# Softmax denominators of four of eight heads summed by VectorE instead of by ScalarE's exponentials

### What is the reference?

```python
h = tok(x, W)                                  # 32 x 512 x 64
h = h + attn(layernorm(h))
h = h + ffn(layernorm(h), edge_index)          # graph attention gate, top 2 of 4 experts
...
    # attn: xw is (32 * 4 windows, 128, 64)
    attn = jnp.einsum('whqd,whkd->whqk', q * scale, k)
    attn = attn + rpb[None]                    # relative position bias, and a mask in the last window
    attn = jax.nn.softmax(attn, axis=-1)
    out = jnp.einsum('whqk,whkd->wqhd', attn, v).reshape(Bb * nW, WINDOW, C)
    out = out @ proj_weight.T + proj_bias
```

### Which lines change?

For heads 4 to 7 the exponentials no longer have `accum_out`. VectorE instead sums `pr` of these four heads with one `tensor_reduce` over 128x512 at the start of step n, behind the copy of `rden` and ahead of the minima of window n+1; it waits for both halves of the exponentials of window n, and the reciprocal waits for it. Heads 0 to 3 stay as they are.

```diff
@@ def attend(n), VectorE
                 if 0 <= n - 1 < NB:
                     dve.wait_ge(S["rdT_mm"], n)
                     v.tensor_copy(rden, bank_y[:, 0:P]).then_inc(S["rdT_kept"], 1)
+                if 0 <= n < NB:
+                    dve.wait_ge(S["probs"], 2 * n + 2)
+                    after("half_sums", v.tensor_reduce(den[n % 2][:, 4:8], pr[:, 4:8, :], AX.X, ALU.add))
                 norms(n, 0)
...
                 if 0 <= n < NB:
-                    if n + 1 == NB:
-                        dve.wait_ge(S["probs"], 2 * n + 2)
+                    need("half_sums")
                     do(v.reciprocal(rd8, den[n % 2]))
@@ def exps(n, half), ScalarE
                 for h in range(4 * half, 4 * half + 4):
-                    last = a.activation(pr[:, h, :], ss[:, h, :], ACT.Exp, bias=nmin[:, h:h + 1], scale=-1.0, accum_out=den[n % 2][:, h:h + 1])
+                    if half:
+                        last = a.activation(pr[:, h, :], ss[:, h, :], ACT.Exp, bias=nmin[:, h:h + 1], scale=-1.0)
+                    else:
+                        last = a.activation(pr[:, h, :], ss[:, h, :], ACT.Exp, bias=nmin[:, h:h + 1], scale=-1.0, accum_out=den[n % 2][:, h:h + 1])
                 last.then_inc(S["probs"], 1)
```

### What did one profiled run look like?

The page is one execution under the profiler, slowest core; times in us unless marked ns, Lnnn a source line. Parts: engine busy times, 40 slices in busy tenths (PEclk is TensorE's granted clock), DMA queues, the critical chain, the costliest instruction groups (busy, mean ns, idle before and its releaser), DMA issues.

```text
span 3408.8 us, 46196 instructions
## 1 busy us (share of the span) xinstructions
PE 2424.5 (71%) x14808; PEld 1341.7 (39%) x14969; DVE 2410.2 (71%) x7056; ACT 1690.3 (50%) x4799; POOL 1963.8 (58%) x1991
## 2 busy tenths in 40 slices
PE   0011115777777777999999999999999999999000
PEld 0011104555555553444444444444444444444000
DVE  7999997787777765666666666666666666666277
ACT  0011104888888874545555555555454545454034
POOL 5661006714111127777777777777777777777572
PEclk6555556999999988999999999999999999999555
DMA  3000000000000000111111111111111111111234
GB/s 110 16 17 6 0 13 11 14 8 5 4 4 4 4 7 13 34 39 34 38 34 39 33 38 34 39 34 33 33 34 38 34 38 34 38 34 35 71 90 120
DMA packets 145765, 107.65 MB, mean 32 GB/s; under 512 B 70944, under 2 KB 138325, under 8 KB 144629
## 3 DMA queue, kind: packets, MB, share of 16 engines
q1 hardware_dynamic: 81941, 78.31, 7.0%
q0 software_dynamic: 63584, 26.38, 6.0%
HBM read 51.26 MB, written 53.29 MB: 31 GB/s over the span
## 4 chain that ended last, share of the span: by engine, by line
POOL 44%; issue 16%; PE 9%; ACT 4%; DVE 4%; DMA 0%; ACTq 0%; DVEq 0%; POOLq 0%
POOL room L356 41%; PE bank L1139 2%; POOL late L370 2%; PE four L1158 2%; ACT attn_room L1002 2%; PE bank L1146 1%; ACT prT L1007 1%; PE bank L1186 1%; PE bank L1167 1%; PE bank L1176 1%; ACT qx L1027 1%; POOL a_tab L348 1%; DVE room L975 0%; PE bank L1177 0%; ACT room L1086 0%
## 5 line engine op out<-in xcount | busy, mean ns | idle before, releaser
L356 POOL DMA_INDIRECT room<-node_rows,src_i x1472 | 1405.7, 955 | 448.5 <-issue 448.5
L1229 PE MATMUL four<-rb_sb,ids 128*128 128x512 bf16 x3006 | 917.8, 386 | 76.9 <-DVE prT L780 62.0
L780 DVE TENSOR_TENSOR prT<-four,late 128x512 f32<-128x512 f32 x576 | 396.2, 688 | 432.7 <-PE four L1229 431.5
L1047 ACT ACTIVATE ids<-bank,mine_f 128x256 bf16<-128x256 f32 x768 | 301.4, 475 | 606.4 <-PE bank L1220 606.4
L1229 PE MATMUL four<-late,ids 128*128 128x512 bf16 x1475 | 567.6, 385 | 0.2
L1229 PEld LDWEIGHTS four<-rb_sb,ids 128*128 128x128 bf16 x3072 | 299.3, 100 | 442.7 <-DVE prT L780 76.8
L1229 PE MATMUL four<-rb_sb,spot_sb 128*128 128x512 bf16 x1502 | 449.6, 379 | 1.7
L348 POOL DMA_INDIRECT a_tab<-rows_sb,addr_i x128 | 132.4, 1034 | 473.0 <-DVE rows_sb L728 352.8
L786 DVE TENSOR_REDUCE room<-prT 128x16 f32<-128x512 f32 x576 | 389.5, 676 | 18.4 <-DVE bank L837 0.5
L1002 ACT ACTIVATE attn_room<-attn_room,nmin 128x128 f32<-128x128 f32 x1024 | 396.3, 396 | 2.8 <-DVE nmin L697 2.8
L342 POOL DMA_INDIRECT room<-dst_tab,s_i x128 | 124.2, 971 | 291.9 <-DVE s_i L506 250.4
(11 more groups left out here) (302 smaller groups left out, 3986.8 us busy)
## 6 DMA issues: line engine op xcount, KB each, us to landing
scan_rows<-room SPq DMA_DIRECT2D x32, 768.0 KB
room<-node_rows,src_i POOLq DMA_INDIRECT x1472
expert_out<-eo SPq DMA_DIRECT2D x32, 512.0 KB, 2.9
room<-expert_out SPq DMA_DIRECT2D x16, 1024.0 KB, 5.5
a_tab<-xn_all SPq DMA_DIRECT2D x4, 1024.0 KB, 7.4
room<-a_tab SPq DMA_DIRECT2D x32, 128.0 KB, 2.2
room<-in_edges SPq DMA_DIRECT2D x2, 1024.0 KB, 6.3
h_sb<-in_emb,tok_i POOLq DMA_INDIRECT x128, 2.5
```

What stands on the lines that cost most here:

```text
L356: gp.indirect_dma_start(nodes[:, c % 2, j, :], None, node_rows, bass.IndirectOffsetOnAxis(ap=src_i[:, c * C + j:c * C + j + 1], axis=0)).t ...
L780: v.tensor_tensor(prod[n % 2], pick_ps[n % 2][:, :].rearrange("p (f l) -> p f l", f=16), low_one[:, j:j + 1, :].to_broadcast([P, 16, LOW]) ...
L1047: last = a.activation(hot_n[:, top, :], key_ps[:, 0:2 * P], ACT.Square, bias=mine_f[:, top:top + 1], scale=-1.0)
L1229: last = t.matmul(pick_ps[k][:, :], spot[n % AHEAD][:, top, k * P:(k + 1) * P], piece[:, top, :, :], start=top + m == 0, stop=top == TOP - ...
```

### How fast was the old version?

| | before |
|---|---|
| time, median of 3 | 3410.7 us (3409.99 to 3413.68) |
| the profiled execution, time | 3410.61 us |
| its span | 3408.8 us |
| PE busy | 2424.5 us (71%) |
| DVE busy | 2410.2 us (71%) |
| ACT busy | 1690.3 us (50%) |
| POOL busy | 1963.8 us (58%) |

### Did it help?

The kernel now needs 2.3% more time.

The changed kernel takes 3491.44 us (median of 4 runs, 3480.07 to 3498.32) against 3410.34 us before; the ratio is 1.0231, with a 95% interval of 1.0213 to 1.0248. It is slower by 81 us, outside the range of the prediction.

What follows compares the result with a forecast made beforehand. The prediction took each attention step to be bound by a loop of TensorE and ScalarE. With 0 removed and 4 to 9 us added, the lower end likelier, it forecast 3415 us, range 3408 to 3430.

Steps and rivals of the forecast that it cites:

- ScalarE's saving is worth nothing: Attention, exponentials of heads 4 to 7: they lie beside TensorE's part of the loop, so shortening them gains 0.
- the reduce starts right behind the copy of `rden`: VectorE, ahead of the minima: the reduce takes 0.68 us, less the 0.39 us wait for scores; minima and oT up to 0.3 us later.
- the delay is absorbed in most steps: Attention steps with one reduce on VectorE: 0 to 0.05 us added each, at 112 steps 0 to 5 us.
- one step in eight already had a reduce there: VectorE, same place before the change: 5.31 us to the next step's copy, no longer than neighbours, so one reduce fits.
- 4 to 9 us: Whole kernel: time added by the later VectorE work in the attention, with 0 removed; the lower end likelier.
- The estimate of 0.25 us for a step with two reduces: Attention, 16 steps: oT comes 0.6 us later, of which 0.25 us reaches the TensorE and ScalarE loop, 4 us.

### Why was the prediction wrong?

The prediction was 3415 us, 3408 to 3430, and likely no difference that matters. The kernel takes 3491.4 us, 81 us more than before. The main cause is that the new reduce cannot start when VectorE comes to it, because it waits for the exponentials of heads 4 to 7: with this wait alone taken out, the reduce kept in its place, the kernel takes 3433.6 us. The prediction set neither this wait nor the clock into its sum.

**That ScalarE's saving is worth nothing: right.** The prediction read it from ScalarE's idle time in front of its copies of the transposed exponentials, 49.9 us in 72 steps. With the shortened exponentials alone the kernel took 3409.2 us against 3410.8 us, and that idle time grew to 77.4 us. The saving was small besides: in the changed kernel four exponentials without sums take 1.28 us from the first start to the last end, about 0.29 us from one to the next, where with sums they start every 0.39 us. The Trainium skill, ScalarE: Activation LUTs, section What ACT_TABLE_LOAD costs, gives about 280 ns and 0.833 ns an element for such an instruction, and an overlap of about 93 ns between neighbours; for 128 elements that is an estimate of 0.29 us from start to start, and the trace agrees.

**That the reduce starts right behind the copy of `rden`: wrong, and this is the main cause.** The prediction priced the reduce, 0.68 us, less VectorE's wait for the scores, and put everything behind it at most 0.3 us later. It did not ask when the data are ready. In a step of the changed kernel the exponentials of heads 4 to 7 run from 1000.74 to 1002.02 us; VectorE is done with its copy, which started at 1001.48, and stands idle until 1002.05, so the time that the reduce could have hidden in passes as a wait. The first minimum starts 1.18 us after the copy, 0.67 us before the change: 0.51 us late. With the same reduce on a tile that is always ready, the wait gone and all else kept, it is 0.88 us and the kernel took 3433.6 us instead of 3491.4 us (the denominators of heads 4 to 7 were a constant in that kernel). The wait makes 58 us of the 81, the work and place of the reduce the other 23 us; the reduce put alone into the kernel before, with all sums kept in the exponentials, cost 24 us (3435.1 us). The idle time in front of the reduce is itself small, 7.5 us in 27 waits between 800 and 1200 us; it costs by what it sets off: with the wait the steps at full clock are 0.25 us longer than without it (5.65 against 5.40 us), 32 us over 128 windows, and the rest of the 58 us goes with more long steps, 26 of the last 88 against 14.

**That the delay is absorbed in most steps: wrong.** The prediction allowed 0 to 0.05 us in 112 of the 128 steps, and 0.25 us in the 16 that already had a reduce in that place. By the timeline the lightest steps at full clock went from 5.09 to 5.31 us, those with two reduces from 5.09 to 5.90 us, and the mean over the pattern of eight steps from 5.32 to 5.65 us, 43 us over 128 windows. The reason stands in the waits of the changed kernel: TensorE waits at the projection for the scaled attention output (oT), 24 times for 12.6 us between 800 and 1200 us, where before it shows no such wait. The path is short: oT, the projection's weight load, the transposes of heads 4 to 7, ScalarE's copy of them, and the evictions of q and v, for which TensorE's next transpose of xn waits. Before, in a light step, oT started 0.43 us ahead of the projection's weight load; since a load that waits for oT starts 0.33 us behind oT's start, 0.10 us of that was free, and another 0.18 us was free ahead of ScalarE's copy. So oT may come 0.28 us late in a light step. It came 0.50 us late, and the step grew by 0.22 us; in the steps with two reduces it came 0.98 us later than before (3.10 us behind the transpose of xn instead of 2.12) and they grew by 0.81 us. In the kernel without the wait it came 0.12 to 0.20 us late in the light steps, and they did not grow. VectorE's share of busy time, 74% in that stretch, said nothing of this margin. That one step in eight already had a reduce there and was no longer than the others was read rightly, and it holds for a reduce that need not wait: in the kernel without the wait the lightest steps take 5.09 us again, and only the steps with two reduces, 5.52 us, and some with the graph attention's matmuls grow. All in all its steps at full clock are 0.08 us longer than before, 10 us over 128 windows, where the prediction had summed 4 to 9 us: that sum is about right for a reduce whose input is ready. The estimate of 0.25 us for a step with two reduces was too low even there, 0.43 us.

**What the prediction left out: TensorE's clock.** The granted clock from 800 to 1200 us fell from 0.96 to 0.89 of full speed (time at 2.4 GHz counts as 1, time at 1.2 GHz as 0.5); 26 of the last 88 steps were long, against 11. The prediction had no term for this. Where the clock fell in a step with the reduce moved, TensorE had been idle for 1.33 us and then waited 0.50 us more for VectorE, and four matmuls took 1.07 us instead of 0.61 us. A step of the changed kernel itself shows the same order: idle for 1.33 us, then 0.31 us more for VectorE's residual (1006.7 us), then a granted clock of 0.50 from 1007 to 1009 us. With three small matmuls a step in TensorE's idle stretch, their result unused, the changed kernel took 3449.1 us at a clock of 0.98, and the kernel before, filled in the same way, 3397.4 us at 0.99. The difference of the two is 52 us, so about 30 us of the 81 are clock lost to VectorE's delays; the steps at full clock stayed as long as they were in both. The Trainium skill, TensorE: Matmul & The Clock Gate, section A second HAM failure mode: psum-queue depth-cycling, says of another kernel, which cycles through PSUM banks, that frequent short idles between groups of matmuls make the clock swing between its two levels; this trace agrees, with a granted clock of 0.89 where the idles grew and of 0.98 where the filler matmuls cut them.

**A reading that fell on the way.** The place ahead of oT is not the cause by itself. With the reduce moved behind oT the light steps took their old time, but the kernel still took 3476.4 us: there the reduce cannot hide in VectorE's wait for the scores (26.7 us, as large as before), and in a step with two pieces of norm work the spread reciprocals and VectorE's residual and rows behind them came so late that TensorE waited 0.50 us for them; the granted clock was 0.87. One reading fits both kernels, but no run isolates it: the wait for the exponentials and the position behind oT put 0.5 to 0.6 us onto VectorE's chain of copy, minima, scaling, second minima and reciprocals, where 0.2 us cost 23 us.

What stays open is which steps lose their clock. In the changed kernel's last 63 steps the long ones lie at the same two places of the pattern of eight or right behind them, but not in every round, and no run here tells why one falls and the next does not. The runs of the changed kernel spread over 18 us, those of the kernel before over 4 us beside it and over 9 us in a later session.

### What carries over to other kernels?

Before you price an instruction that moves to another engine, look up in the timeline when its input is ready and when that engine comes to it: idle time behind the instruction hides it only if it can start at once. Measure the margin of the first result that another engine takes from behind it, along the path to the next step and with the producer's own time taken off (here 0.28 us for oT in a light step, though 0.43 us lie between its start and that of the projection's weight load), since the busy share does not show it. Where TensorE runs in short bursts, count a new wait twice, as time and as clock, and test the second part with filler matmuls in its idle stretch.

### What did the runs show of the hardware?

Three 128x64 f32 matmuls a step with no use, in a stretch where TensorE idled, made the kernel before faster, 3397.4 us against 3409.3 us (ratio 0.9965, 0.9951 to 0.9979), by a granted clock of 0.99 instead of 0.96. An exponential of 128x128 without its sum starts 0.29 us after its neighbour, with it 0.39 us, and a reduce of 128x512 on VectorE (0.68 us) replaced four such sums, worth about 0.4 us together.
